# Ten graphs in place of eight with probabilities turned by VectorE and exchanged through DRAM, in a new order of calls

## The edit

Graphs 4 (k = 2, g = 0) and 12 (k = 6, g = 0) join `BLOCK_GRAPHS`. Their `transpose_probs` and `probs_out` calls go, `turn_probs`, `write_probs` and `read_probs` calls come. The lists of all five engines are in a new order from behind the first head scores on. No function is changed and none is new. The diff, cut to its core:

```diff
@@ -407,7 +407,7 @@
     return attend[m - L3_W[0][2]], 4 * pairs
 
 
-BLOCK_GRAPHS = (5, 6, 7, 8, 9, 13, 14, 15)
+BLOCK_GRAPHS = (4, 5, 6, 7, 8, 9, 12, 13, 14, 15)
 
 
 def by_blocks(k, g):
@@ -523,17 +523,19 @@
     load_v_bias(0)
     load_x(3, 4, 8)
     load_adj(1, 2, 8)
-    load_adjT(0)
-    load_v_bias(1)
+    load_rows1(0)
+    load_rows1(1)
     load_matrix(4)
     load_matrix(3)
-    load_adjT(1)
-    load_rows1(0)
-    load_rows1(1)
     load_matrix(5)
+    load_matrix(6)
+    write_probs(2, 0, 0)
+    write_probs(2, 0, 1)
+    write_probs(2, 0, 2)
+    read_probs(2, 0)
     load_matrix(7)
-    load_matrix(6)
     write_probs(2, 1, 0)
+    load_adjT(0)
     write_probs(2, 1, 1)
     write_probs(2, 1, 2)
     load_matrix(8)
@@ -542,34 +544,40 @@
     write_probs(3, 0, 1)
     write_probs(3, 0, 2)
     read_probs(3, 0)
+    load_matrix(9)
     write_probs(3, 1, 0)
     write_probs(3, 1, 1)
     write_probs(3, 1, 2)
     read_probs(3, 1)
     load_matrix(10)
+    load_v_bias(1)
     load_o_bias()
-    load_matrix(9)
     load_matrix(11)
     load_matrix(13)
     load_matrix(12)
     write_probs(4, 0, 0)
     write_probs(4, 0, 1)
+    load_rows3(0)
     write_probs(4, 0, 2)
     read_probs(4, 0)
     write_probs(4, 1, 0)
     write_probs(4, 1, 1)
     write_probs(4, 1, 2)
+    load_adjT(1)
     read_probs(4, 1)
-    load_rows3(0)
     load_matrix(14)
     load_rows3(1)
+    load_matrix(15)
     load_matrix(16)
-    load_matrix(15)
-    load_matrix(17)
+    write_probs(6, 0, 0)
+    write_probs(6, 0, 1)
+    write_probs(6, 0, 2)
+    read_probs(6, 0)
     write_probs(6, 1, 0)
     write_probs(6, 1, 1)
     write_probs(6, 1, 2)
     read_probs(6, 1)
+    load_matrix(17)
     write_probs(7, 0, 0)
     write_probs(7, 0, 1)
     write_probs(7, 0, 2)
@@ -870,20 +878,20 @@
     head_scores(0, 1)
 
 
+    project_k(1, 0)
     transpose_probs(0, 0, 0)
+    project_k(1, 1)
+    project_q(1, 0)
+    project_q(1, 1)
     transpose_probs(0, 0, 1)
-    project_q(1, 0)
-    project_k(1, 0)
-    project_q(1, 1)
+    transpose_probs(0, 0, 2)
     project_q(1, 2)
-    transpose_probs(0, 0, 2)
     transpose_probs(0, 1, 0)
+    heads_product(0, 0)
+    project_k(1, 2)
     transpose_probs(0, 1, 1)
-    heads_product(0, 0)
-    project_k(1, 1)
-    project_k(1, 2)
+    turn_heads(0, 0)
     transpose_probs(0, 1, 2)
-    turn_heads(0, 0)
     project_v(1, 0)
     heads_product(0, 1)
     project_v(1, 1)
...
@@ -894,56 +902,53 @@
     head_scores(1, 0)
     similarity(0, 0, 0)
     project_k(2, 0)
+    project_k(2, 1)
+    head_scores(1, 1)
     project_q(2, 0)
-    project_q(2, 1)
-    head_scores(1, 1)
-    project_k(2, 1)
-    project_k(2, 2)
+    linear(0, 0, 0, 0)
     transpose_probs(1, 0, 0)
     transpose_probs(1, 0, 1)
+    project_q(2, 1)
+    project_q(2, 2)
     transpose_probs(1, 0, 2)
-    project_q(2, 2)
-    transpose_x(3, 0)
+    project_k(2, 2)
+    transpose_probs(1, 1, 0)
     heads_product(1, 0)
-    linear(0, 0, 0, 0)
+    transpose_probs(1, 1, 1)
+    transpose_h(0, 0, 1)
     turn_heads(1, 0)
     project_v(2, 0)
-    transpose_h(0, 0, 1)
+    transpose_x(3, 0)
     head_scores(2, 0)
+    project_v(2, 1)
     transpose_x(3, 1)
-    project_v(2, 1)
-    transpose_probs(1, 1, 0)
-    transpose_probs(1, 1, 1)
-    transpose_probs(1, 1, 2)
     linear(0, 0, 0, 1)
     head_scores(2, 1)
     project_k(3, 0)
     project_k(3, 1)
-    transpose_probs(2, 0, 0)
-    transpose_probs(2, 0, 1)
     project_k(3, 2)
-    transpose_probs(2, 0, 2)
+    transpose_probs(1, 1, 2)
+    similarity(0, 0, 1)
     heads_product(1, 1)
-    similarity(0, 0, 1)
+    project_q(3, 0)
...
     project_q(7, 2)
-    project_k(7, 2)
-    project_out(5, 1)
-    head_scores(7, 0)
     left_right(4, 0, 1)
     left_right(4, 0, 2)
     linear3(4, 0, 0)
+    scores3(4, 0, 0)
+    scores3(4, 0, 1)
     linear3(4, 0, 1)
-    transpose_probs(6, 0, 0)
-    transpose_probs(6, 0, 1)
-    scores3(4, 0, 0)
-    transpose_probs(6, 0, 2)
-    scores3(4, 0, 1)
+    transpose_delta3(4, 0, 0)
+    heads_product(6, 0)
     transpose_h(5, 0, 0)
     transpose_h(5, 0, 1)
-    heads_product(6, 0)
-    transpose_delta3(4, 0, 0)
+    context3(4, 0, 0)
+    transpose_delta3(4, 0, 1)
+    head_scores(7, 0)
     project_v(7, 0)
     project_out(6, 0)
-    context3(4, 0, 0)
     left_right(5, 0, 0)
-    transpose_delta3(4, 0, 1)
     heads_product(6, 1)
     project_v(7, 1)
     head_scores(7, 1)
...
@@ -1440,138 +1442,135 @@
     k_out(0, 2)
     exponentials(0, 0, 0)
     x_high(1, 0)
+    x_high(1, 1)
     exponentials(0, 0, 1)
-    x_high(1, 1)
     exponentials(0, 0, 2)
     exponentials(0, 1, 0)
+    probs_out(0, 0, 0)
     exponentials(0, 1, 1)
-    probs_out(0, 0, 0)
     probs_out(0, 0, 1)
     probs_out(0, 0, 2)
-    probs_out(0, 1, 0)
     exponentials(0, 1, 2)
     q_out(1, 0)
     heads_copy(0, 0)
+    k_out(1, 0)
+    k_out(1, 1)
     q_out(1, 1)
+    probs_out(0, 1, 0)
     q_out(1, 2)
-    k_out(1, 0)
     probs_out(0, 1, 1)
     probs_out(0, 1, 2)
+    k_out(1, 2)
     split_high(3)
+    normalise(0)
+    heads_copy(0, 1)
     split_high(4)
-    heads_copy(0, 1)
-    k_out(1, 1)
-    k_out(1, 2)
-    normalise(0)
     x_high(2, 0)
...
@@ -2151,177 +2147,178 @@
     score_max(1, 0, 0)
     score_max(1, 0, 1)
     score_max(1, 0, 2)
-    add_residual(1)
+    score_max(1, 0, 3)
+    split_low(3)
+    score_max(1, 1, 0)
     maxima(0, 0, 0)
     exp_bias(0, 0, 0)
-    score_max(1, 0, 3)
-    score_max(1, 1, 0)
     score_max(1, 1, 1)
+    deltas(0, 0, 0)
+    score_max(1, 1, 2)
+    linear_out(0, 0, 0, 0)
+    add_residual(1)
     y_stats(1)
-    score_max(1, 1, 2)
+    y_aggregate(1)
+    heads_inverse(1, 0)
     score_max(1, 1, 3)
-    heads_inverse(1, 0)
-    split_low(3)
-    y_aggregate(1)
     split_low(4)
-    linear_out(0, 0, 0, 0)
     heads(1, 0)
-    v_out(2, 0)
     add_residual(2)
     y_stats(2)
+    v_out(2, 0)
+    y_aggregate(2)
     score_max(2, 0, 0)
     score_max(2, 0, 1)
     score_max(2, 0, 2)
     score_max(2, 0, 3)
-    y_aggregate(2)
     x_low(3, 0)
     x_low(3, 1)
+    denominator(0, 0, 0)
+    score_max(2, 1, 0)
+    score_max(2, 1, 1)
+    score_max(2, 1, 2)
+    linear_out(0, 0, 0, 1)
+    heads_inverse(2, 0)
+    score_max(2, 1, 3)
+    turn_probs(2, 0, 0)
+    turn_probs(2, 0, 1)
+    turn_probs(2, 0, 2)
+    heads_inverse(1, 1)
     split_low(5)
-    score_max(2, 1, 0)
-    linear_out(0, 0, 0, 1)
-    heads_inverse(1, 1)
-    score_max(2, 1, 1)
-    deltas(0, 0, 0)
-    denominator(0, 0, 0)
-    score_max(2, 1, 2)
-    score_max(2, 1, 3)
+    maxima(0, 0, 1)
+    heads(1, 1)
+    exp_bias(0, 0, 1)
     v_out(2, 1)
-    heads(1, 1)
-    maxima(0, 0, 1)
+    masked_delta(0, 0, 0)
+    linear_out(0, 0, 0, 2)
+    deltas(0, 0, 1)
     add_residual(3)
     y_stats(3)
+    join(0, 0, 0)
     y_aggregate(3)
-    turn_probs(2, 1, 0)
-    masked_delta(0, 0, 0)
-    linear_out(0, 0, 0, 2)
-    exp_bias(0, 0, 1)
-    join(0, 0, 0)
     z_stats(0, 0, 0)
-    z_variance(0, 0, 0)
...
@@ -2894,87 +2896,85 @@
     constants()
     edges(0)
 
+    edges(1)
     y_norm(0)
-    edges(1)
     h_low(0, 0, 0)
     y_norm(1)
     edges(2)
     h_low(0, 0, 1)
-    edges3(0)
     y_norm(2)
     y_norm(3)
+    h_low(1, 0, 0)
     norm_scale(0, 0, 0)
+    apply_gain(0, 0, 0)
+    apply_shift(0, 0, 0)
     edges(3)
-    apply_gain(0, 0, 0)
-    h_low(1, 0, 0)
+    y_norm(4)
     h_low(1, 0, 1)
-    apply_shift(0, 0, 0)
...
```

More of the change, by code:

```diff
@@ L1471, in scalar_program @@
     exponentials(1, 0, 2)
+    exponentials(1, 1, 0)
+    exponential(0, 0, 0)
+    probs_out(1, 0, 0)
+    probs_out(1, 0, 1)
+    exponentials(1, 1, 1)
+    probs_out(1, 0, 2)
     q_out(2, 0)
+    q_out(2, 1)
+    normalise(1)
+    q_out(2, 2)
+    heads_copy(1, 0)
     k_out(2, 0)
     k_out(2, 1)
-    exponential(0, 0, 0)
+    probs_out(1, 1, 0)
     k_out(2, 2)
[L1477 to L1485, removed]
+    probs_out(1, 1, 1)
     h_out(0, 0, 1)
     exponentials(1, 1, 2)
-    split_high(5)
-    probs_out(1, 1, 0)
+    exponentials(2, 0, 0)
     x_high(3, 0)
     x_high(3, 1)
-    probs_out(1, 1, 1)
-    probs_out(1, 1, 2)
-    exponentials(2, 0, 0)
+    normalise(2)
     exponentials(2, 0, 1)
     exponentials(2, 0, 2)
-    probs_out(2, 0, 0)
     k_out(3, 0)
     k_out(3, 1)
-    k_out(3, 2)
+    probs_out(1, 1, 2)
+    split_high(5)
     heads_copy(1, 1)
[L1502 to L1510, removed]
     q_out(3, 0)
     q_out(3, 1)
+    k_out(3, 2)
+    exponential(0, 0, 1)
+    exponentials(2, 1, 0)
+    h_out(1, 0, 0)
+    exponentials(2, 1, 1)
+    normalise(3)
     q_out(3, 2)
     split_high(6)
+    exponentials(2, 1, 2)
     split_high(7)
+    h_out(1, 0, 1)
     heads_copy(2, 0)
-    h_out(1, 0, 1)
+    relu(0, 0)
     exponential(1, 0, 0)
     exponential(1, 0, 1)
-    relu(0, 0)
+    normalise(4)
     h_out(0, 1, 0)
+    split_high(8)
     exponentials(3, 0, 0)
     exponentials(3, 0, 1)
-    normalise(4)
-    heads_copy(2, 1)
     exponentials(3, 0, 2)
     h_out(2, 0, 0)
+    heads_copy(2, 1)
```

(323 more changed lines are left out.)

763 lines of the change are left out of this document (353 added, 410 removed).

## The program it belongs to

```python
# layer 0: attention with 12 heads, masked by adj
scores = einsum('bhqd,bhkd->bhqk', q, k) / sqrt(HD) + beta * adj_e
probs  = softmax(where(adj_e > 0, scores, -9e15)); out = einsum('bhqk,bhkd->bhqd', probs, v)
# layer 1: two steps: softmax(h h^T / sqrt(D)) * adj, three linears, upper/diagonal/lower, layer norm, relu
# layer 2: attention with 12 heads, bias 2 * adj
p = softmax(einsum('bqhd,bkhd->bhqk', q, k) * D**-0.5 + bias); out = einsum('bhqk,bkhd->bqhd', p, v) @ Wo.T + bo
# layer 3: two steps: exp(u) * adj from left and right matrices, one linear, layer norm, relu
x = _layernorm(x + layer(x, ...))        # after each of the four
```

## Baseline

| | before |
|---|---|
| median of 3 runs | 400.25 us (399.84 to 401.17) |
| profiled execution | 399.04 us; span 397.3 us (cores 395.4 to 397.3) |
| granted TensorE clock | 0.989 to 0.992 |
| TensorE matmul busy | 374.4 us (94%) |
| VectorE busy | 296.2 us (75%) |
| ScalarE busy | 228.7 us (58%) |
| GpSimd busy | 204.3 us (51%) |
| SyncE's DMA queue | 31.73 MB, 31.3% of 16 engines' span |

### Its profile

One profiled execution on the slowest core, in us unless ns is written; L12 is line 12 of the kernel. 1 busy time (PEld: TensorE's weight loads), 2 busy tenths in 40 slices (PEclk: granted clock), 3 DMA queues, 4 the chain that ended last, 5 costly groups with the idle time before them and its releaser, 6 DMA issues.

```text
span 397.3 us, 9216 instructions; the slowest of 8 cores (395.4 to 397.3 us)
## 1 busy us (share of the span) xinstructions
PE 374.4 (94%) x3089; PEld 344.0 (87%) x3089; DVE 296.2 (75%) x1071; ACT 228.7 (58%) x721; POOL 204.3 (51%) x303
## 2 busy tenths in 40 slices
PE   7989999999999989999999789999999999999980
PEld 6889989999988978999988688999899999998860
DVE  2453877778878877978999877987995575559686
ACT  3589989854518322424538786959673344354552
POOL 2402161352326564578657773381774291663985
PEclk9999999999999999999999999999999999999996
DMA  7997013142510670203044840334365000000012
GB/s 186 221 206 164 2 61 122 54 112 55 135 26 5 146 150 0 62 0 120 1 117 107 137 143 2 120 112 108 87 161 134 14 2 0 16 2 1 21 50 90
DMA packets 32085, 32.32 MB, mean 81 GB/s; under 512 B 1828, under 2 KB 32038, under 8 KB 32038
## 3 DMA queue, kind: packets, MB, share of 16 engines
q1 hardware_dynamic: 32032, 31.73, 31.3%
q10 hardware_dynamic: 6, 0.00, 0.0%
HBM read 23.86 MB, written 7.86 MB: 80 GB/s over the span
## 4 chain that ended last, share of the span: by engine, by line
PE 79%; ACT 6%; DVE 5%; POOL 4%; issue 3%; DMA 2%; SPq 1%; DVEq 0%; POOLq 0%; ACTq 0%
PE psum L104 20%; PE psum L105 19%; PE psum L106 19%; PE psum L773 5%; PE psum L666 3%; PE psum L743 3%; ACT probs L1306 3%; PE psum L735 3%; PE psum L695 2%; PE psum L677 2%; DMA raw<-in_L_gnn_Wk_dram 2%; PE psum L830 2%; DVE scores L1839 2%; PE psum L618 1%; POOL y_vareps L2828 1%
## 5 line engine op out<-in xcount | busy, mean ns | idle before, releaser
L1306 ACT ACTIVATE probs<-scores,neg_max 128x128 f32<-128x128 f32 x192 | 74.8, 396 | 11.8 <-DVE neg_max L1839 11.8
L104 PE MATMUL psum<-high,hT_low 128*128 128x384 f32 x192 | 68.8, 359 | 0.0
L105 PE MATMUL psum<-low,hT_high 128*128 128x384 f32 x192 | 64.8, 337 | 0.0
L106 PE MATMUL psum<-high,hT_high 128*128 128x384 f32 x192 | 64.7, 337 | 0.0
L1839 DVE CUSTOM_DVE_ANT_0 scores<-psum,edge_bias 128x128 f32<-128x128 f32 x192 | 42.7, 285 | 8.2 <-issue 5.1
L104 PE MATMUL psum<-xT_high,low 128*128 128x256 f32 x144 | 42.4, 294 | 1.1 <-DVE xT_low L1813 0.5
L104 PE MATMUL psum<-hT_high,low 128*128 128x256 f32 x144 | 41.6, 289 | 0.6 <-DVE hT_low L2021 0.6
L106 PE MATMUL psum<-xT_high,high 128*128 128x256 f32 x144 | 40.2, 279 | 0.0
L105 PE MATMUL psum<-xT_low,high 128*128 128x256 f32 x144 | 40.1, 279 | 0.0
L106 PE MATMUL psum<-hT_high,high 128*128 128x256 f32 x144 | 40.1, 279 | 0.0
L105 PE MATMUL psum<-hT_low,high 128*128 128x256 f32 x144 | 40.1, 278 | 0.0
(11 more groups left out here) (160 smaller groups left out, 1090.3 us busy)
## 6 DMA issues: line engine op xcount, KB each, us to landing
between_dram<-probs SPq DMA_DIRECT2D x24, 256.0 KB, 2.6
scores<-between_dram SPq DMA_DIRECT2D x32, 192.0 KB, 4.0
out_dram<-x SPq DMA_DIRECT2D x8, 192.0 KB, 1.9
raw<-in_L_gnn_WsT_dram SPq DMA_DIRECT2D x2, 576.0 KB, 9.3
raw<-in_L_gnn_WlT_dram SPq DMA_DIRECT2D x2, 576.0 KB, 10.6
raw<-in_L_gnn_WrT_dram SPq DMA_DIRECT2D x2, 576.0 KB, 6.0
raw<-in_L_gnn_W_leftT_dram SPq DMA_DIRECT2D x2, 576.0 KB, 4.5
raw<-in_L_gnn_W_rightT_dram SPq DMA_DIRECT2D x2, 576.0 KB, 6.5
```

The costliest lines, as they stand in the source:

```text
L104: pe.matmul(out, sl, mh, start=(i == 0), stop=False)
L105: pe.matmul(out, sh, ml, start=False, stop=False)
L106: last = pe.matmul(out, sh, mh, start=False, stop=(i == n - 1))
L1306: ins = act.activation(out, src, ACT.Exp, scale=-1.0, bias=core.neg_max[:, g, pos:pos + 1], accum_out=core.row_sum[:, k % 2, g, pos:pos + 1])
```

## Timing with the edit

New time over old: 1.0262, so slower.

The changed kernel takes 410.69 us (median of 4 runs, 409.44 to 411.70) against 400.04 us before: ratio 1.0262, interval 1.0225 to 1.0299. It is 10.7 us slower, and outside the range given. In some executions, of the kernel before as of changed ones, the cores of one die show a lower granted clock and the time is several per cent longer; every time and ratio in this document is of the other executions.

The account below looks back on a forecast made before the run. The prediction took TensorE to bound the kernel nearly throughout: 400.25 us less 2.6 for transposes, nothing for the DRAM trip or order, gives 397.6 us, 8 times in 10 between 393.8 and 401.8 us.

Parts of the forecast that it names:

- What bounds the kernel: Where the two graphs move (40 to 80, 240 to 280 us): TensorE bound, busy 39.50 and 39.47 of 40 us.
- 24 transposes are 2.6 us: Two graphs' probability transposes leave TensorE's path, 12 each at 0.109 us: 2.6 us less.
- Other matmuls fill the trip, so I add nothing: The moved graphs' trip through DRAM, some 9 us in all, is covered by other matmuls: nothing added.
- None for the order: New order of the lists: may give or take a microsecond, taken as zero in the sum.
- strongest way to the slower side: TensorE waits on row loads ahead of matrices 4 and 3, or late VectorE: 402 us; slower had chance 0.24.

## Review

### Why the prediction was wrong

**The main cause.** The kernel is slower because the new order of the lists makes TensorE wait at two places, and the matmuls behind each wait run at a low clock. On the slowest core TensorE stood 4.57 us near 40 us and 5.99 us near 230 us; these 10.6 us are as much as its idle time grew (22.9 to 33.5 us). Every core has the second wait, 3.0 to 6.6 us, and five of the eight have the first, 1.5 to 4.6 us. The granted clock was 0.67 for 5 us behind the first and 0.50 for 5 us and 0.91 for 5 more behind the second, some 4.6 us of work lost. Put into the kernel before one at a time, with none of the further graphs, the row loads ahead of the matrices took it from 400.3 to 405.2 us, and the new order of the stretch from about 200 to 240 us took it from 399.7 to 407.2 us. About 3 us of the latter are two waits at the ends of the part put in, which the changed kernel doesn't have, so the two pieces are worth some 4.9 and 4 to 5 us of the 10.7. Both were shown in the old kernel, and the first in the changed kernel too, where it gave back about 4 us; that the second is worth as much there rests on its waits alone. The pieces aren't a sum: one further graph alone, in the old order, took 403.8 us against 399.7, and the three together would be more than the 10.7 us.

**What bounds the kernel: right, and it should have been read further.** TensorE was busy 39.5 of 40 us where the graphs move. But the step looked only at the windows of the two graphs that move. The largest loss fell in the stretch between, where a graph that had been exchanged all along met a new order and VectorE had little room: from 220 to 230 us it was busy 8.6 of 10 us before and 9.2 in the changed kernel.

**24 transposes are 2.6 us: right in size, not in effect.** The group of transposes fell from 12.5 to 10.1 us. One further graph alone, in the old order, is worth 1.3 us by the same sum, and it gave no time back: the kernel took 403.8 us against 399.7. TensorE came earlier to the next v matmuls and waited there 1.0 us, on every core, for a PSUM bank that VectorE's score maxima free; 1.0 of the 1.3 us went there. On the slowest core waits of 1.7 and 1.5 us for reads from DRAM, at two graphs that were exchanged before too, took the rest and more.

**"Other matmuls fill the trip, so I add nothing": right for the two trips that it priced, wrong for one that it didn't.** The reads of both graphs that moved are in time on every core of the changed kernel. The step didn't ask what the new order does to the eight trips that were there already. For graph 9, which is turned through DRAM in both kernels, the kernel before had 21.9 us from head scores to v matmuls, and no wait; that cover was nearly used up. The new list took three projections, 3.2 us, out of it, and the trip took some 3 us longer: a small load stood between the writes and the reads, a weight load right behind the reads, and the last read landed after 7.2 us (in the kernel before the four took 3.4 to 5.1 us). The wait was 5.99 us. What the weight load alone does was not measured.

**"None for the order": the step that failed.** The order was put at about one microsecond either way and at nothing in the sum. The two pieces of it that were tried measured 4.9 us and 7.5 us (4 to 5 without the two waits at its ends). The prediction had named the row loads ahead of the matrices as its strongest way to the slower side, and that mechanism came true, but it priced it with something else, half of a trip through DRAM open before one graph's v matmuls, 402 us. The row loads alone gave 405.2 us, and of the trip of graph 9 5.99 us stood open, more than the half. The diff and the trace before held the numbers: matrix 3 was issued at 15.7 us, ten loads of 192 KB moved ahead of it, and ScalarE split it at 35 us, with the heads' copy behind it. In the changed kernel it was issued at 31.5 us and its split began at 41.0 us.

**What the prediction didn't have at all: the clock.** A wait can cost more than its length. The granted clock behind the second wait was 0.50, that is 1.2 GHz in place of 2.4, after TensorE had stood still, and 24 matmuls with v took 1.51 us in place of 0.86; behind the first it was 0.67 in the mean of 5 us. The Trainium skill, "TensorE: Matmul & The Clock Gate", Part 1, describes the throttled state as the default, which activity releases; the traces agree, with some 4.6 us on the slowest core here.

**What stays open.** Which of the calls in the stretch matters most isn't settled. Moving the v matmuls of graph 9 behind the projections took their wait away and left 410.2 us, since the first projection then waited 2.8 us for VectorE (the low part of its input) on seven of eight cores and two more waits of 1.3 and 1.7 us followed; putting the stretch of all four lists back into the changed kernel took that wait away on five cores, made a 4.0 us wait at its end and took 410.3 us. How much of the 10.7 us the two further graphs cost within the changed kernel is open too, and it need not be little, since one of them alone cost 4.1 us in the old order. Their own reads are never waited for, but the reads of graph 7 are waited for up to 3.0 us in versions of the changed kernel with the order of the DMA queue put back, and 1.5 us at most in the kernel before. And it is open why the reads land late on some cores and not on others: with both moves of the queue put back, one core waited 1.4 us at the v matmuls of graph 9 and had a span of 396.5 us, another 4.7 us there and 2.25 us at those of graph 7, and 405.3.

### What to carry to other kernels

Where every engine runs a fixed list and the bottleneck is 94% busy, a reordering isn't free by default: for each load or exchange that the diff moves, take the slack from the trace (landing to first use, against what is now queued or computed ahead), also for items that the diff doesn't name as changed. Check a trip through DRAM against its slowest landing and the slowest core, not the median, and leave room for the clock behind each exposed wait on TensorE (here some 4.6 us for 10.6 us of waits on the slowest core, some 3 us for a wait of 3.0 us on another, both estimates from the granted clock of their windows, and nothing for one of 2.8 us on a third). Lists tuned together are hard to mix: the three splices tried here opened new waits of 2.8, 4.0 and twice 1.5 us, so a splice's own waits have to be counted before its time is read.

### What the runs showed of the hardware

- How long TensorE had waited didn't by itself tell when the clock was low. In the changed kernel with both moves of the DMA queue put back, the 24 v matmuls of graph 9 took 1.51 us behind a wait of 1.69 us on one core, which had waited 1.89 us shortly before as well. On another they took 0.86 us behind a wait of 2.93 us, and the granted clock of the 5 us after that was 0.66. In the changed kernel itself, 5 us at a granted clock of 0.50 followed a wait of 3.01 us on one core, and 1.00 throughout followed one of 2.78 us on another.
- The landing of the same transfers differs much between the cores of one execution. With the row loads put back behind the matrices, a write of 256 KB landed after 10.5 us on one core, where its like landed after 3.0 to 4.1 us on another.
- The four reads of graph 9 landed after 4.2 to 7.2 us with 576 KB of weights issued right behind the last of them, and after 3.4 to 5.1 us in the kernel before, where three loads of 192 KB came first and the weights 1.7 us later. That order alone doesn't bring the short landings: with both moves of the queue put back they took 3.9 to 6.6 us on the slowest core. The Trainium skill, "DMA: Bandwidth & Descriptors", section "Queues, rings and completion order", says that one copy is spread over up to 16 engines and that completion isn't in order of issue. The late landing is in line with that and doesn't prove it. No run took the weight load away by itself.
- With waits on DRAM exposed, the cores of one execution differed by up to 10 us (400.2 to 410.0 us), and which core is slowest changed from run to run; before, they lay between 395.4 and 397.3 us in the traced execution.
